# Two-choice MoE layers around a recurrent memory, one core: finished routed tiles scattered by token row and read back by plain transfers

**Profiler page.** One profiled execution on the slowest core, in us unless ns is written; L12 is line 12 of the kernel. 1 busy time (PEld: TensorE's weight loads), 2 busy tenths in 40 slices (PEclk: granted clock), 3 DMA queues, 4 the chain that ended last, 5 costly groups with the idle time before them and its releaser, 6 DMA issues.

```text
span 1336.4 us, 23677 instructions
## 1 busy us (share of the span) xinstructions
PE 1135.1 (85%) x7836; PEld 856.9 (64%) x7836; DVE 737.3 (55%) x1637; ACT 670.3 (50%) x1472; POOL 456.0 (34%) x532
## 2 busy tenths in 40 slices
PE   3881599999976999999999998899786999999850
PEld 2770488888863565565564554466675888888750
DVE  4866543334344778778778856245475333434453
ACT  6853255555533655655656645354362555555420
POOL 4581433334050322323313010022184333331576
PEclk9996699999987999999999999899797999999985
DMA  8641698889330111111111100445272566674344
GB/s 296 159 127 64 148 248 199 215 209 197 98 103 21 48 44 36 48 34 46 48 32 48 17 16 17 126 95 127 63 284 68 137 147 156 152 154 101 99 146 149
DMA packets 202851, 151.00 MB, mean 113 GB/s; under 512 B 156145, under 2 KB 184434, under 8 KB 201970
## 3 DMA queue, kind: packets, MB, share of 16 engines
q1 hardware_dynamic: 188818, 111.83, 31.9%
q0 software_dynamic: 13632, 37.24, 10.9%
q10 hardware_dynamic: 288, 0.42, 0.1%
HBM read 65.57 MB, written 46.66 MB: 84 GB/s over the span
## 4 chain that ended last, share of the span: by engine, by line
PE 65%; DVE 12%; DMA 7%; POOL 6%; ACT 5%; issue 4%; SPq 0%; POOLq 0%; DVEq 0%; ACTq 0%
PE ps L691 15%; PE ps L766 6%; PE ps L767 6%; PE ps L768 6%; PE ps L785 6%; PE ps L786 6%; PE ps L787 6%; PE ps L945 4%; PE ps L971 4%; DMA dyn<-dyn 4%; PE ps L912 4%; POOL dyn L605 3%; DVE dyn L1330 1%; DVE ov_lo L1330 1%; PE ps L979 1%
## 5 line engine op out<-in xcount | busy, mean ns | idle before, releaser
L1330 DVE SCALAR_TENSOR_TENSOR dyn<-dyn 128x512 f16<-128x512 f32 (+1 forms) x228 | 166.7, 736 | 313.5 <-ACT dyn L1050 313.4
L1090 ACT ACTIVATE dyn<-ps,cst 128x256 f32<-128x256 f32 x440 | 182.5, 465 | 287.8 <-PE ps L768 262.7
L766 PE MATMUL ps<-dyn,ov_hi 128*128 128x256 f16 x880 | 245.9, 279 | 21.9 <-DMA dyn<-dyn 21.9
L785 PE MATMUL ps<-ov_hi,dyn 128*128 (+1 forms) x880 | 243.0, 276 | 20.7 <-DVE dyn L1330 20.7
L593 POOL DMA_INDIRECT dyn<-xd,token x156 | 154.9, 993 | 277.6 <-DMA dyn<-dyn 192.8
L767 PE MATMUL ps<-dyn,ov_hi 128*128 128x256 f16 x880 | 246.1, 280 | 0.0
L768 PE MATMUL ps<-dyn,ov_lo 128*128 128x256 f16 x880 | 245.9, 279 | 0.0
L786 PE MATMUL ps<-ov_hi,dyn 128*128 (+1 forms) x880 | 242.9, 276 | 0.0
L787 PE MATMUL ps<-ov_lo,dyn 128*128 (+1 forms) x880 | 242.8, 276 | 0.0
L605 POOL DMA_INDIRECT dyn<-yg,gidx x128 | 128.8, 1006 | 116.2 <-DMA yg<-dyn 76.1
L1050 ACT ACTIVATE dyn<-dyn 128x512 f16<-128x512 f32 (+1 forms) x236 | 155.4, 659 | 17.6 <-DVE dyn L1631 2.7
(11 more groups left out here) (218 smaller groups left out, 1784.9 us busy)
## 6 DMA issues: line engine op xcount, KB each, us to landing
yg<-dyn SPq DMA_DIRECT2D x78, 256.0 KB
b<-w_experts SPq DMA_DIRECT2D x10, 512.0 KB, 4.3
spill_hi<-ov_hi SPq DMA_DIRECT2D x9, 512.0 KB, 3.3
spill_lo<-ov_lo SPq DMA_DIRECT2D x9, 512.0 KB, 4.6
x<-x_in SPq DMA_DIRECT2D x8, 512.0 KB, 10.6
dyn<-w_experts SPq DMA_DIRECT2D x8, 512.0 KB, 4.1
xd<-dyn SPq DMA_DIRECT2D x8, 512.0 KB, 3.5
qd<-b SPq DMA_DIRECT2D x8, 512.0 KB, 2.6
```

The costliest lines, as they stand in the source:

```text
L766: pe.matmul(dst, we_hi[:, w], moving(0, c), start=c == 0, stop=False)
L785: pe.matmul(dst, hh(u)[:, k, tok], we_hi[:, w], start=k == 0, stop=False)
L1090: act.activation(gel[:, k, :], P[(u % 2) * 2 + g][:, (k % 2) * TR:(k % 2 + 1) * TR], ACT.Gelu, scale=1.0 / (SX * SW), bias=cst[:, bass.ds( ...
L1330: return dve.scalar_tensor_tensor(dst, src, scale, hi, ALU.mult, ALU.subtract)
```

**Old kernel.**

- time, median of 3: 1334.81 us (1332.43 to 1338.06)
- profiled execution: 1338.24 us, span 1336.4 us
- busy: PE, DVE, ACT, POOL: 1135.1, 737.3, 670.3, 456.0 us
- share of the chain that ended last: PE, DVE, DMA, POOL, ACT: 65%, 12%, 7%, 6%, 5%
- gathers from `xd` (L593, POOL): 156, mean 993 ns
- gathers from `yg` (L605, POOL): 128, mean 1006 ns
- weighted adds into `x` (L1554, DVE, 128x256): 128, mean 483 ns
- stores to `yg`: 78 of 256 KB

**Task.**

```python
def _L0_ffn_ref(hidden, ...):
    router_probs = softmax(flat @ router_w + router_b)
    topk_probs, topk_idx = jax.lax.top_k(router_probs, 2)
    weights = zeros_like(router_probs).at[arange(T)[:, None], topk_idx].add(topk_probs)
    shared_out = gelu(flat @ sw1 + sb1) @ sw2 + sb2
    h1 = gelu(einsum('td,edh->teh', flat, rw1) + rb1[None])
    expert_out = einsum('teh,ehd->ted', h1, rw2) + rb2[None]
    return shared_out + einsum('ted,te->td', expert_out, weights)
...
x = x + 0.5 * ffn(layernorm(x))
x = x + attn(layernorm(x))     # eight steps; each takes the gradient of (w0, w1, ln)
x = x + 0.5 * ffn(layernorm(x))
```

**Patch.** Four parts. (1) A finished routed tile is no longer stored by slot: GpSimd scatters it by indirect DMA, 128 rows at a time, to row `2 * token + choice` of `yt` (rows of padding go to rows behind), and SyncE's queue loads 256 tokens with both choices at a time (`load_back`), into two buffers in the first layer and six in the second. The scatter of tile i stands on GpSimd ahead of the gather of tile i + 4. The row numbers come from `slot_rows`. (2) In the second layer the adds are made in half chunks from the third of the last eight shared tiles on. (3) In the memory steps GpSimd adds the four products of the layer-norm gradient before one product with ones, in place of four. (4) At the start the order of loads, weight splits, router steps and `front_low` (now on VectorE alone) is another.

```diff
-            def store_tile(r):
-                sp.wait_ge(y_out.sem, y_out.at(routed_at(r)))
-                i = r % NTILE
-                sp.dma_start(yg[i * TR:(i + 1) * TR, :].rearrange("(t p) d -> p t d", p=128), ybuf(r))\
-                  .then_inc(y_st[r % 2].sem, 16)
+            def all_scattered(n):
+                for i in range(2):
+                    done = [r for r in range((n + 1) * NTILE) if r % 2 == i]
+                    sp.wait_ge(y_st[i].sem, y_st[i].at(len(done) - 1))
+
+            def load_back(n, half_chunk):
+                g = n * 2 * NM + half_chunk
+                before = g - (2 if n == 0 else 6)
+                if before >= n * 2 * NM:
+                    sp.wait_ge(r_ok.sem, r_ok.at(before))
+                row = half_chunk * TR
+                row = 2 * (row + (1 if row >= NOROW else 0))
+                sp.dma_start(gbuf(g).rearrange("p j k d -> p j (k d)"),
+                             yt[row:row + 2 * TR, :].rearrange("(j p k) d -> p j (k d)", p=128, k=2))\
+                  .then_inc(gb[gslot(g)].sem, 16)
...
             routed(1)
+            all_scattered(1)
+            for i in range(6):
+                load_back(1, i)
             for M in range(NM):
+                for h in range(2):
+                    if 2 * M + h + 6 < 2 * NM:
+                        load_back(1, 2 * M + h + 6)
...
-                for i in range(NTILE):
+
+                def gather_tile(i):
                     r = n * NTILE + i
...
-            def gather(n, M):
-                for h in range(2):
-                    g = n * 2 * NM + 2 * M + h
-                    if g >= 2:
-                        pool.wait_ge(r_ok.sem, r_ok.at(g - 2))
-                    for j in range(2):
-                        for k in range(2):
-                            at = M * NT + 2 * h + j
-                            pool.indirect_dma_start(gbuf(g)[:, j, k, :], None, yg,
-                                                    bass.IndirectOffsetOnAxis(ap=gidx[:, k, at:at + 1], axis=0))\
-                                .then_inc(gb[g % 2].sem, 16)
...
+                def scatter_tile(i):
+                    r = n * NTILE + i
+                    pool.wait_ge(y_out.sem, y_out.at(routed_at(r)))
+                    for h in range(2):
+                        pool.indirect_dma_start(yt, bass.IndirectOffsetOnAxis(ap=dest[:, 2 * i + h:2 * i + h + 1], axis=0),
+                                                ybuf(r)[:, h, :], None).then_inc(y_st[r % 2].sem, 16)
+
+                for i in range(4):
+                    gather_tile(i)
+                pool.wait_ge(dst_ok.sem, dst_ok.at(n))
+                for i in range(NTILE):
+                    scatter_tile(i)
+                    if i + 4 < NTILE:
+                        gather_tile(i + 4)
...
+            def ln_sum(c):
+                pool.wait_ge(q_ok.sem, q_ok.at(c))
+                pool.tensor_tensor(yn[:, 0:2, :], yn[:, 0:2, :], yn[:, 2:4, :], ALU.add).then_inc(q_sum.sem, 1)
+                pool.wait_ge(q_sum.sem, q_sum.at(c, 1))
+                pool.tensor_tensor(yn[:, 0, :], yn[:, 0, :], yn[:, 1, :], ALU.add).then_inc(q_sum.sem, 1)
...
-                for j in range(NT):
-                    pe.wait_ge(q_ok.sem, q_ok.at(c, j + 1))
-                    last = pe.matmul(PB[3][:, 0:D], ones, yn[:, j, :], start=j == 0, stop=j == NT - 1)
-                last.then_inc(dln_ps.sem, 1)
+                pe.wait_ge(q_sum.sem, q_sum.at(c))
+                pe.matmul(PB[3][:, 0:D], ones, yn[:, 0, :], start=True, stop=True).then_inc(dln_ps.sem, 1)
...
+            def slot_rows(n):
+                step = steps_of(dst_ok, n)
+                step(dve.tensor_tensor(where_to, ps_tok[0], second, ALU.add))
+                step(dve.scalar_tensor_tensor(twice, second, float(NOROW), where_to, ALU.not_equal, ALU.add))
+                step(dve.tensor_tensor(twice, twice, where_to, ALU.add))
+                step(dve.scalar_tensor_tensor(where_to, where_to, float(NOROW), cst[:, C_PAD:C_PAD + NHALF],
+                                              ALU.is_equal, ALU.mult))
+                step(dve.tensor_tensor(dest[:, :], twice, where_to, ALU.add))
...
             for u in range(2 * BEFORE[0]):
                 next_tile(u)
                 if u < 4:
                     front_norm(0, u + 4)
-                elif u == 4:
+                if u < 7:
+                    front_low(0, u + 1)
+                if u == 4:
+                    split_weights(1)
+                elif u == 5:
                     choose(0, 0, 0)
                     choose(0, 0, 1)
...
-            for M in range(BEFORE[1], NM):
-                for h in range(2):
-                    next_tile(shared_at(1, M, h))
-                take_back(1, M - BEFORE[1])
+            halves = [(M, h) for M in range(NM) for h in range(2)]
+            for u in range(2 * (NM - BEFORE[1])):
+                next_tile(shared_at(1, BEFORE[1], 0) + u)
+                if u >= 2:
+                    for i in (2 * u - 4, 2 * u - 3):
+                        take_half(1, *halves[i])
             drain()
-            for M in range(NM - BEFORE[1], NM):
-                take_back(1, M)
+            for i in range(4 * (NM - BEFORE[1]) - 4, 2 * NM):
+                take_half(1, *halves[i])
```

More of the change, by code:

```diff
@@ L27 @@
 FLOOR = 12582912.0
+YROWS = 2 * (NM * TOK + 1)
 SX = 64.0
@@ L46 @@
 C_TOK = C_IO + 128
-C_EB = C_TOK + NCOL
+C_PAD = C_TOK + NCOL
+C_EB = C_PAD + NHALF
 C_END0 = C_EB + E
@@ L98, in macaron_kernel @@
     xd = nc.dram_tensor("xd", (NM * TOK + 1, 2 * D), H, kind="Internal").ap()
-    yg = nc.dram_tensor("yg", (NTILE * TR, D), F, kind="Internal").ap()
+    yt = nc.dram_tensor("yt", (YROWS + NTILE * TR, D), F, kind="Internal").ap()
     qd = nc.dram_tensor("qd", (NM, 128, NT * 2 * D), H, kind="Internal").ap()
@@ L135, in macaron_kernel @@
         arow = sb("arow", [128, 2, NCOL])
-        gidx = sb("gidx", [128, 2, NCOL], U32)
         token = sb("token", [128, NHALF], U32)
+        dest = sb("dest", [128, NHALF], U32)
         run = sb("run", [128, E])
@@ L173, in xnf, with gslot, gturn @@
             return dyn[:, 10240 + (f % 2) * 1024:10240 + (f % 2 + 1) * 1024].rearrange("p (j d) -> p j d", j=NT)
+        def gslot(g):
+            return 2 + g % 2 if g < 2 * NM else (g - 2 * NM) % 6
+        def gturn(g):
+            if g < 2 * NM:
+                return g // 2
+            return (g - 2 * NM) // 6 + (NM if gslot(g) in (2, 3) else 0)
         def gbuf(g):
-            return dyn[:, 10240 + (g % 2) * 1024:10240 + (g % 2 + 1) * 1024]\
-                .rearrange("p (j k d) -> p j k d", j=2, k=2)
+            at = 8192 + gslot(g) * 1024
+            return dyn[:, at:at + 1024].rearrange("p (j k d) -> p j k d", j=2, k=2)
         def xr(r):
@@ L306, in macaron_kernel @@
         ps_pos = P[7][:, 0:(BT + 1) * E].rearrange("p (j e) -> p j e", j=BT + 1)
-        ps_tok = P[7][:, 256:256 + NHALF]
+        ps_tok = [P[7][:, 256 + k * NHALF:256 + (k + 1) * NHALF] for k in range(2)]
         c_in, c_sb2, c_b2, c_sc = ev("consts_in", 16), ev("sb2_in", 16), ev("b2_in", 16), ev("scan_consts_in", 16)
@@ L324, in macaron_kernel @@
                                       ev("front_xn", NT))
[L325 to L330, removed]
+        xh_ok, xl_ok = ev("front_hi"), ev("front_lo")
         fx_ld = [ev(f"front_transposed{i}", 16) for i in range(4)]
@@ L336, in macaron_kernel @@
         pos_ps = ev("positions_in_psum")
-        tb, ub, gi = ev("place_steps", 10), ev("tile_table_steps", 5), ev("gather_index_steps", 3)
+        tb, ub, gi = ev("place_steps", 10), ev("tile_table_steps", 5), ev("weights_halved", 2)
         b_ok, a_ok = ev("row_one_hots"), ev("last_rows_then_half_tiles", 6)
-        tok_ps, tok_ok = ev("token_of_slot_in_psum"), ev("token_of_slot")
+        tok_ps, tok_ok, dst_ok = ev("token_of_slot_in_psum"), ev("token_of_slot", 2), ev("slot_row_steps", 5)
         mm1_ps, gelu_ok = ev("hidden_in_psum", 2), ev("gelu_done", IC)
@@ L346, in macaron_kernel @@
         xt_ld = [ev(f"tile{i}_transposed", 16) for i in range(4)]
-        y_st = [ev(f"tile_out{i}_stored", 16) for i in range(2)]
-        gb = [ev(f"half_chunk{i}_gathered", 64) for i in range(2)]
+        y_st = [ev(f"tile_out{i}_scattered", 32) for i in range(2)]
+        gb = [ev(f"half_chunk{i}_loaded", 16) for i in range(6)]
         r_a, r_ok = ev("first_expert_added", 2), ev("half_chunk_returned", 2)
@@ L355, in macaron_kernel @@
         w0h, w0l = ev("w0_hi"), ev("w0_lo")
-        s_st, s_mv, s_ve, s_rs, s_xn = (ev("attn_stats", NT), ev("attn_mean_var", NT), ev("attn_var_eps"),
-                                        ev("attn_rstd"), ev("attn_xn", NT))
+        s_st, s_mv, s_rs, s_xn = (ev("attn_stats", NT), ev("attn_mean_var", NT), ev("attn_rstd_steps", 2),
+                                  ev("attn_xn", NT))
         s_xh, s_xl = ev("attn_hi"), ev("attn_lo")
@@ L362, in macaron_kernel @@
         kv_ps, kv_s = ev("kv_in_psum", NT), ev("kv_silu", NT)
```

(186 more changed lines are left out.)

**After the run.** The edit cost 0.99% of the run time.

The change makes the kernel about 1% slower: 1346.93 us in the median of five runs (1339.62 to 1348.53) against 1332.43 us (1331.17 to 1338.06), ratio 1.0099, 95% interval 1.0074 to 1.0123. The profiled execution of the kernel after took 1339.62 us, the shortest of the five, and the one of the kernel before 1338.24 us, longer than all five of its plain runs; so the two traces lie 1.1 us apart where the medians lie 14.5 apart. The same code, profiled again beside the experiments, took 1346.23 us.

The account below looks back on a forecast made before the run. The prediction took TensorE to bound the routed tiles and GpSimd's indirect gathers the end. Gains of 58 us against losses of 36 gave -22 us: 1313 us, range 1283 to 1342.

Parts of the forecast that it names:

- TensorE sets the pace of routed tiles, 5.3 us: Routed stages: while routed tiles run, TensorE limits the kernel, with 34 evictions in 180 us, 5.3 us a tile.
- The end comes 37 us earlier: End of second layer: plain loads replace gathers, twelve of sixteen half chunks added earlier; end near 1299, 37 us less.
- VectorE's release from its waits during the last shared tiles gives 3: Last shared tiles: VectorE no longer waits for gathers, 3 us less.
- The first combine gains 7 us: First combine: eight gathers leave its path, about 7 us less.
- The memory steps gain 11 us in eight: Memory scan: three of four f32 products leave the path, 1.4 us times eight, 11 us less.
- Nothing certain at the front: Start of the kernel: the new order was expected to give nothing certain.
- The gather now stands behind the eviction: Routed tiles: loop of 11.2 us plus one 5.3 tile over three periods, 5.5 us a tile; about 18 us lost.
- Nine spills stretch transposes, 2 us each, 18 us on top: First routed stage: nine spills stretch transposes, old slack of some 5 us gone; about 2 us each, 18 us lost.
- The sum of losses: Routed stages: the loop's 18 us and the spills' 18 us, 36 us together.
- the sum of gains: End, first combine, memory scan and VectorE's release: 37, 7, 11 and 3 us, 58 us together.
- strongest way to end slower: Routed stages: spills cost 6 us each, scatter ahead of gather 0.7 us a tile; +109 - 58, about 1386 us.

**Why the kernel is slower, and where the prediction failed.**

The main cause is one line of order. GpSimd gathers the rows of routed tile i + 4 only behind the two scatters of tile i, which wait for its eviction; before, the gathers ran ahead as far as four buffers let them. TensorE, which ran without a gap in the second routed stage and waited 2.9 us for transposed rows in the first, now waits 22.0 us for them in the second and 34.6 us in the first. The rest of the two stages' loss, 4 and 8 us, is TensorE's busy time for the same products, 202.9 us against 199.0 and 209.4 against 200.1; its granted clock was 1.00 in both in the second stage, and 0.97 against 0.99 in the first. The two stages take 65.8 us more in the first profile, and everything the change gains elsewhere is 64.7 us; the other runs of the same code are some 7 us longer and make it 1% slower. With the gather put ahead of the two scatters and nothing else changed, the kernel fell from 1348.0 to 1277.6 us, 57 us below the kernel before (1334.4).

- "TensorE sets the pace of routed tiles, 5.3 us": right before the change (5.24 in the second layer, 5.37 in the first), no longer after.
- "The end comes 37 us earlier, and VectorE's release from its waits during the last shared tiles gives 3": the sum is right, 41.8 us for 40, the parts in part by luck. The forecast counted from the eviction at 1286.5 us as that of the last shared tile, but the last one stands 5 us later, at 1291.7. From the end of the true last eviction to the end of the run it is 34.2 us less (44.1 to 9.9), and the shared tiles before it take 7.6 us less where 3 were forecast.
- "The first combine gains 7 us": 5.7. "The memory steps gain 11 us in eight": 9.9 in seven. "Nothing certain at the front": 6.1 us gained.
- "The gather now stands behind the eviction; eviction, four issues, landing, transpose and one tile must fit three tile periods": the right mechanism, and the right form of the sum. From the eviction to the product the chain shows 12.2 to 13.7 us in nine passes; three measured periods of 5.92 less one tile of 5.24 are 12.5 on average. I had put 11.2. This is the step that failed: the term was mis-sized. Transpose and landing were taken as 3.5 and 2.73 us, the transpose from the first tile of a stage and the landing from the end of the run. In the stage itself they take 3.6 to 5.6 and 2.8 to 4.5 us on the chain, 7.8 together in the mean for 6.2 priced; all the other terms come out as they were put. Divided by three periods and multiplied by 38 tiles, 1.3 us of loop is 0.43 a tile and 16 us a stage.
- "Nine spills stretch transposes, 2 us each, 18 us on top": the first stage lost 13.8 us more than the second, 1.5 a spill, near the forecast, but not by the step named. The longest transpose on the chain there takes 5.05 us (9.94 before); the gather's landing is long instead, 4.6 to 7.3 us where a spill was issued just ahead of it and 2.8 to 3.9 elsewhere. That the size still came out is luck. No run moved or left out the spills, so their share is not shown by itself. The loop's own share was 26 us in each stage instead of 9.
- The sum of losses was 36 where 66 was measured, the sum of gains 58 where 65 was. A loss that was half its size turned a slower kernel into a forecast of -22 us. The "strongest way to end slower", 0.7 us a tile by the loop and 6 us a spill, about 1386 us, has the loop as it came (0.68 in the second layer); its price of a spill was four times the 1.5 above. The prediction gave "slower" a chance of 0.15.

How the loop's cost divides: with the wait for the eviction alone put into the kernel before, its plain stores kept, the time rose from 1334.4 to 1361.3 us, 27 us. With one of the two scatters moved out of the way of the gather, the kernel after fell from 1348.0 to 1321.1, 27 us, and with the gather ahead of both, so that it waits for the eviction one tile earlier, to 1277.6, another 43. So neither the lost lead nor the scatters ahead of the gather is the whole; they add up in one loop. Why landing and transpose lengthen in it is open: they did in the kernel with the wait and no scatter too (4.1 and 4.1 us in one pass). The scatters as such cost next to nothing here: with them behind the gather, routed tiles take 5.43 and 5.29 us, 0.06 and 0.05 above the kernel with plain stores.

The profiler's window of an indirect gather's issue, 0.99 us in the median here, must not be read as the transfer. "Perfetto Trace Analysis" in the Trainium skill, section "DMA Instruction — SWDGE (GPSIMD)", says that it ends when the descriptors are made and not when the data has moved; by that rule the trace agrees, with 2.8 to 4.5 us from the issue of a gather to its landing on the chain of the second stage.

**What to carry to other kernels.**

When work is added to an in-order queue that also feeds a pipeline, ask what each item waits for: an item that waits for the end of tile i must not stand ahead of one that feeds tile i + 4. Write the loop as a sum against the number of periods it must fit, and price each term in the middle of the busy stage, not from its first tile or the run's last. Even that may be too little: the second routed stage of the kernel before has transposes of 3.8 us in the median, and with 3.8 in place of 3.5, 0.1 us a tile more, the forecast would still have been 1321 us, faster (an estimate from this case's numbers). In the loops that were measured, landing and transpose were longer than that. So take a range, and where its upper end passes the limit, count the loss as likely. Then look for an order with the same work in which the loop isn't there.

**What the runs showed of the hardware.**

GpSimd and VectorE hold each other up in the memory steps. GpSimd's sum of 128x512 f32 takes 3.58 us in the median and 2.37 at the least, the one of 128x256 0.79:

```profile
L674 POOL TENSOR_TENSOR dyn<-dyn x8: 2373/3583/3586, 491.5 to 844.6; 128x512 f32<-128x512 f32 x8
```

```profile
L1727 DVE SCALAR_TENSOR_TENSOR b<-b,sm,csc x32: 471/708/1497, 492.7 to 849.7; 128x256 f32<-128x256 f32 x32
```

```profile
L1691 DVE SCALAR_TENSOR_TENSOR b<-b,sm,csc x32: 476/478/482, 463.4 to 828.9; 128x256 f32<-128x256 f32 x32
```

These rows give least, median and greatest ns of a line: the sum in the kernel after, VectorE's products with the query's norm weights in the same kernel, and the same products before. Meanwhile VectorE works on 128x2304 f32 with two inputs from SBUF (2.61 us), and its next products go from 0.48 to as much as 1.50 us. The first step is a comparison that the kernel makes by itself, since VectorE's instruction there is another (L1812, one tensor input) and takes 1.41 us. First step, then a later one:

```profile
491.38 1.41 DVE L1812 TENSOR_SCALAR ov_hi<-ov_hi,sm 128x2304 f32<-128x2304 f32 x1
491.54 2.37 POOL L674 TENSOR_TENSOR dyn<-dyn 128x512 f32<-128x512 f32 x1 [1.11 <-DVE dyn L1808]
```

```profile
642.99 2.61 DVE L1815 SCALAR_TENSOR_TENSOR ov_hi<-ov_hi,sm 128x2304 f32<-128x2304 f32 x1
643.15 3.58 POOL L674 TENSOR_TENSOR dyn<-dyn 128x512 f32<-128x512 f32 x1 [1.11 <-DVE dyn L1808]
```

Both sums end 1.12 to 1.13 us after VectorE's instruction (493.91 after 492.79, 646.73 after 645.60): the 1.2 us that it is shorter are the 1.2 us that the sum is shorter. So GpSimd's sum waits for VectorE's instruction, and its own work is some 1.1 us, an estimate from these rows. The first of VectorE's products behind it, which starts while the sum is at work, is longer by about as much (1.50 us in place of 0.48). The step still gains, since TensorE's products were on its chain and these are not. "SBUF — State Buffer" in the Trainium skill, section "Who interferes with whom", states that a VectorE instruction with two SBUF inputs contends with a GpSimd one that reads SBUF; the trace agrees, with 3.58 us for the sum beside such an instruction. No run here had the sum without VectorE beside it.
